# P and the output products in plain float32 on parts of TensorE's array; y and u kept whole

## The chip, the cores and the metric

The kernel runs on one core of one Trainium2 chip. The metric is the device time of one execution in microseconds (us). TensorE does the matrix products, VectorE and ScalarE empty its accumulators (PSUM banks) and do the elementwise work, POOL (GpSimd) helps them, and SP issues nearly all DMAs.

## What is computed

`x` holds 128 graphs of 64 nodes with 512 features; `adj` is one 64x64 mask for all graphs. Per graph (cut to what matters):

```python
z_l, z_g, v = h @ W_lang.T, h @ W_grav.T, h @ W_V.T
A_l = maximum(cosine(z_l, z_l), 0) * not_eye
A_g = exp(-d2(z_g, z_g) / (2 * sigma * sigma)) * not_eye
K = w_l * row_stochastic(A_l * adj) + (1 - w_l) * row_stochastic(A_g * adj)
x = layernorm(x + (K @ v) @ W_O.T)
```

## The kernel before

**Weights.** At the start the products `W_lang.T W_lang`, `W_grav.T W_grav` and `W_V.T W_O.T` are made once. Of the two symmetric ones only the upper triangle is kept, with the diagonal blocks halved (`tri`); the third is `wvo`. With `y = tri x`, the product `x.T y` plus its own transpose gives all inner products of a graph.

**Groups.** The 8192 rows are worked in 16 groups of 8 graphs, 512 rows, as 4 tiles (`t`) of 2 graphs. VectorE transposes a group (`xt_raw`). A float32 value is split in two numbers of a shorter format, float32r: `hi`, written by ScalarE, and `lo`, the rest, by POOL. One float32 product is then three short ones (`three`: hi hi, hi lo, lo hi).

**TensorE's work for a group** (`body` of TensorE, L1174): 8 products `y` (two metrics, four blocks of 128 features, 60 matmuls) and 4 products `u = x wvo` (48 matmuls), all of 512 columns, each into one of four `ring` banks (`fill`, L1114). Then P, the inner products (`inner_products`, L1144): 32 matmuls of 256 columns into `p_banks`. To keep the accuracy with one matmul, its fixed side holds x's hi and lo beside each other (`xt_pair`) and its moving side holds y's hi and lo (`y_both`); ScalarE, VectorE and POOL add the four quarters (`copy_p`, `add_p`, `move_p`, `mix`). From P the kernel matrix K of each graph is made, turned (`k_turned`) and split (`kernel_hi`, `kernel_lo`) into block-diagonal 128x128 matrices. Last come the output products K u (`attend`, L1161): 12 matmuls of 512 columns into two `o_bank` banks, done one group later, between the next group's work.

**Emptying a ring bank** takes two steps: ScalarE writes hi (`take_hi`, L467), VectorE subtracts it from the bank and writes lo (`take_lo`, L763). A bank is free for its next use when lo is written.

**Order.** Every engine's queue is written out by hand: a start, the first two groups, a loop over two groups at a time, and a wind-down for the last two groups (A and B_), in which the output products use p_bank and the ring as well. `add_residual` (L853) adds an output product to the loaded `x_res` and sums rows, ScalarE's `squares` follows, then `normalize` and the store by SP.

Of the kernel before, what the change touches and what calls it, by code (L numbers as in the profile page):

```python
# [25 lines left out]
ALU = mybir.AluOpType  # L26
# [5 lines left out]
P = 128  # L32
EPS = 1e-8
LN_EPS = 1e-5
DMA = 16
# [4 lines left out]
def graph_attention_kernel(  # L40
# [33 lines left out]
    LAST_Y = USES[7]  # L74
# [13 lines left out]
    x_t = x.rearrange("b n d -> (b n) d").rearrange("(g t p) d -> g p t d", t=T, p=P)  # L88
    out_t = out.rearrange("b n d -> (b n) d").rearrange("(g t p) d -> g p t d", t=T, p=P)
# [4 lines left out]
    with ExitStack() as ctx:  # L94
# [6 lines left out]
        def sem(name):  # L101
# [23 lines left out]
        xt_pair = [sb(f"xt_pair{i}", [P, C, T, 2 * P], F32R) for i in range(2)]  # L125
        xt_lo = [pair[:, :, :, N:N + P] for pair in xt_pair]

        y_both = sb("y_both", [P, C, 2, 2, GT], F32R)
        y_hi, y_lo = y_both[:, :, 0], y_both[:, :, 1]

        u_hi = [sb(f"u_hi{i}", [P, T, D], F32R) for i in range(2)]
        u_lo = [sb(f"u_lo{i}", [P, T, D], F32R) for i in range(2)]


        raw = {"lang": x_res[0], "grav": x_res[1], "v": xt_raw, "o": x_in}
        split = {
            "lang": (y_hi[:, :, 0, :], y_lo[:, :, 0, :]),
            "grav": (y_hi[:, :, 1, :], y_lo[:, :, 1, :]),
            "v": (xt_hi[1], u_lo[1]),
        }  # L140
        wo_t_hi, wo_t_lo = u_hi[0], u_lo[0]

        p_sb = sb("p_sb", [P, PAIRS, 2, 2, 2, N])
        p_far = sb("p_far", [P, PAIRS, 2, 2, N])
        p_mix = sb("p_mix", [P, PAIRS, 2, 2, N])
        s_sb = sb("s_sb", [P, 2, T, N])
        p_turned = p_sb[:].rearrange("p b a k h m -> p b (a k h m)").rearrange("p b (s x) -> p b s x", s=2)
# [13 lines left out]
        kt_hi = sb("kt_hi", [P, T, P], F32R)  # L161
        kt_lo = sb("kt_lo", [P, T, P], F32R)
        warm = kt_hi[:].rearrange("p t n -> p (t n)")
# [9 lines left out]
        p_banks = ctx.enter_context(nc.psum_tensor("p_banks", [P, 2 * D], F32))  # L173
        p_bank = [p_banks[:, a * D:(a + 1) * D] for a in range(2)]
# [17 lines left out]
        xt_pair_done = sem("xt_pair_done")  # L192
# [4 lines left out]
        p_ready, p_copied, p_saved = sem("p_ready"), sem("p_copied"), sem("p_saved")  # L197
        p_far_ready, mix_ready = sem("p_far_ready"), sem("mix_ready")
# [9 lines left out]
        kt_hi_done, kt_lo_done = sem("kt_hi_done"), sem("kt_lo_done")  # L208
# [6 lines left out]
        u_raw_done, u_lo_done = sem("u_raw_done"), sem("u_lo_done")  # L215

        Z, A, B_ = G - 3, G - 2, G - 1
        WINDING = ([(A, use) for use in USES[0:9]] +
                   [(B_, use) for use in USES[0:8]] +
                   [(A, use) for use in USES[9:12]] +  # L220
# [8 lines left out]
        def bank_of(i, use, winding=False):  # L229
            return ring[(WINDING.index((i, use)) if winding else USES.index(use)) % RING]  # L230

# [12 lines left out]
        def p_halves():  # L244

            both = p_banks[:].rearrange("p (a s f) -> p s a f", a=2, s=2)
            return both[:, 0], both[:, 1]

        def loads_of(g, parity):

            return DMA // 2 * (g - parity) + DMA
# [18 lines left out]
        def _(sp):  # L270
# [9 lines left out]
            def load_residual(g):  # L280
                sp.dma_start(x_res[g % 2][:], x_t[g]).then_inc(x_res_loaded[g % 2], DMA)

            def store(g):
                for t in range(T):
                    sp.wait_ge(normed, T * g + t + 1)
                    sp.dma_start(out_t[g, :, t, :], x_res[g % 2][:, t, :]).then_inc(stored, DMA)
# [18 lines left out]
            for t in range(T):  # L305
                sp.wait_ge(pool_normed, t + 1)
                sp.dma_start(out_t[A, :, t, :], x_res[0][:, t, :]).then_inc(stored, DMA)
            for t, (done, n) in enumerate(((dve_normed, 1), (dve_normed, 2), (normed, T * A + 1), (normed, T * A + 2))):
                sp.wait_ge(done, n)
                sp.dma_start(out_t[B_, :, t, :], x_res[1][:, t, :]).then_inc(stored, DMA)  # L310
# [3 lines left out]
        def _(pool):  # L314
# [12 lines left out]
            ordered(nc.gpsimd.memset(kt_lo[:].bitcast(F32), 0.0))  # L327
# [18 lines left out]
            def transposed_lo(g, parity, c):  # L346

                pool.wait_ge(xt_hi_done, C * g + c + 1)
                nc.gpsimd.tensor_tensor(xt_lo[parity][:, c], xt_raw[:, c, :].rearrange("p (t n) -> p t n", t=T),  # L349
                                        xt_hi[parity][:, c, :].rearrange("p (t n) -> p t n", t=T),  # L350
                                        ALU.subtract).then_inc(xt_lo_done, 1)
# [3 lines left out]

            def mix(i, pair):

                pool.wait_ge(p_far_ready, PAIRS * i + pair + 1)
                for h in range(2):
                    rows = slice(h * N, (h + 1) * N)  # L360
                    nc.gpsimd.tensor_tensor(p_mix[rows, pair], p_sb[rows, pair, :, :, h, :], p_far[rows, pair],  # L361
                                            ALU.add).then_inc(mix_ready, 1)

                    pool.wait_ge(mix_ready, 2 * (PAIRS * i + pair) + h + 1)
# [7 lines left out]
            def body(i, parity, finish=True, close=True):  # L372
# [7 lines left out]
                mix(i, 0)  # L380
                transposed_lo(i + 1, 1 - parity, 3)
                mix(i, 1)
# [7 lines left out]
            def wind_down():  # L390
                inverse_norms(Z)
                transposed_lo(B_, 1, 0)
                inverse_deviations(Z - 1)
# [3 lines left out]
                mix(A, 0)  # L397
                mix(A, 1)
                inverse_norms(A)
                inverse_deviations(Z)  # L400
                mix(B_, 0)
                mix(B_, 1)
# [14 lines left out]
        def _(act):  # L417
# [40 lines left out]
            def transposed_hi(g, parity, c):  # L458

                act.wait_ge(xt_turned, C * g + c + 1)  # L460
                nc.scalar.copy(xt_hi[parity][:, c, :], xt_raw[:, c, :]).then_inc(xt_hi_done, 1)  # L461
# [5 lines left out]
            def take_hi(i, parity, *use, winding=False):  # L467

                dst = {"y": lambda k, c: y_hi[:, c, k, :],
                       "u": lambda t: u_hi[parity][:, t, :]}[use[0]](*use[1:])  # L470
                hi_of_bank(dst, bank_of(i, use, winding)[:], uses_to(i, use, winding))

            def pair_up(i, parity, c):

                act.wait_ge(xt_hi_done, C * i + c + 1)
                blocks = xt_pair[parity][:, c].rearrange("p t (q n) -> p t q n", n=N)[:, :, 0:4:3, :]
                nc.scalar.copy(blocks, xt_hi[parity][:, c, :].rearrange("p (t q n) -> p t q n", t=T, q=2)
                               ).then_inc(xt_pair_done, 1)

            def copy_p(i, pair, finish=True):  # L480
# [3 lines left out]
                nc.scalar.copy(p_sb[:, pair].rearrange("p a k h m -> p a (k h m)"), p_halves()[0]).then_inc(p_copied, 1)  # L484

            def move_p(i, pair):

                act.wait_ge(p_saved, PAIRS * i + pair + 1)
                for h in range(2):
                    rows, far = slice(h * N, (h + 1) * N), slice((1 - h) * N, (2 - h) * N)  # L490
                    done = nc.scalar.copy(p_far[rows, pair], p_sb[far, pair, :, :, h, :])  # L491
                done.then_inc(p_far_ready, 1)
# [27 lines left out]
            def kernel_hi(g):  # L520
                act.wait_ge(k_crossed, g + 1)
                for h in range(2):
                    rows = slice(h * N, (h + 1) * N)
                    done = nc.scalar.copy(kt_hi[rows, :, rows], k_turned[rows, 1])
                done.then_inc(kt_hi_done, 1)

# [13 lines left out]
            def body(i, parity, finish=True, close=True):  # L540

                def take(*use):
                    take_hi(i, parity, *use)

                take("y", LANG, 3)
                if finish:
                    cross_rows(i - 1)
                    exponential(i - 1)
                take("y", LANG, 0)
                pair_up(i, parity, 0)  # L550
                pair_up(i, parity, 1)
                take("y", GRAV, 0)
                take("y", GRAV, 3)
                if close:
                    normalize(parity, 0, i - 1)
                    normalize(parity, 1, i - 1)
                take("y", LANG, 2)
                take("y", GRAV, 2)
                pair_up(i, parity, 2)
                transposed_hi(i + 1, 1 - parity, 0)  # L560
                take("y", LANG, 1)
                pair_up(i, parity, 3)
                take("y", GRAV, 1)
                if finish:
                    cross_k(i - 1)
                    kernel_hi(i - 1)
                transposed_hi(i + 1, 1 - parity, 1)
                take("u", 0)
                copy_p(i, 0, finish)
                transposed_hi(i + 1, 1 - parity, 2)  # L570
                move_p(i, 0)
                take("u", 1)
                if close:
                    normalize(parity, 2, i - 1)
                transposed_hi(i + 1, 1 - parity, 3)
# [5 lines left out]
                move_p(i, 1)  # L581
                if finish:
                    squares(i - 1, 1 - parity, 1)
                take("u", 2)
                if finish:
                    squares(i - 1, 1 - parity, 2)
# [702 lines left out]
```

## Time and profile before

| | |
|---|---|
| median of 3 runs | 546.31 us (545.73 to 546.42) |
| the profiled execution | 545.96 us, of which the span is 544.10 |
| TensorE busy | 532.3 us, 98% of the span |
| VectorE, ScalarE, POOL busy | 79%, 77%, 31% |
| granted clock of TensorE | 0.997 of full speed |
| chain that ended last | TensorE 89%, VectorE 3%, DMA 3% |

The span runs from the first to the last instruction of the profiled execution. A busy share is a mean over the whole span. The chain of waits is followed back from the last instruction and names the engine that held up the end at each moment.

### The profile page before, as it was taken

What the parts mean: (1) busy time and instruction counts of PE and PEld (TensorE: products, weight loads), DVE (VectorE), ACT (ScalarE), POOL (GpSimd) and SP (SyncE); (2) the same over time, 40 slices, a digit from 0 to 9 for tenths busy, and PEclk for the clock granted to TensorE, in tenths of its full rate; (3) what the DMA queues carried; (4) which work ended last, traced back from release to release, by engine and by line L of the source; (5) the groups of instructions that cost most, each with busy time, mean ns of one, the idle gap of its engine ahead of it and who ended that gap; (6) DMA issues with size and microseconds to landing.
All of it is one profiled execution on the core that took longest, in us unless ns stands there. A gap on an engine that the chain in (4) does not pass through costs nothing.

```text
span 544.1 us, 8894 instructions
## 1 busy us (share of the span) xinstructions
PE 532.3 (98%) x2607; PEld 449.8 (83%) x2607; DVE 430.4 (79%) x1026; ACT 419.7 (77%) x943; POOL 169.8 (31%) x181
## 2 busy tenths in 40 slices
PE   8999999999999999999999999999999999999993
PEld 7978888888888888888888888888888888888881
DVE  4735788878797887878798887879788787978785
ACT  4545676878797887879788787879788787889774
POOL 1032415141422405142331514142240514333204
PEclk9999999999999999999999999999999999999998
DMA  8990708054290918357090927529091734712134
GB/s 303 147 171 2 78 0 78 1 70 164 37 197 0 169 63 112 119 54 178 13 187 31 150 81 72 160 34 197 0 162 69 114 117 55 177 59 96 40 116 155
DMA packets 152246, 54.78 MB, mean 101 GB/s; under 512 B 133796, under 2 KB 133796, under 8 KB 152228
## 3 DMA queue, kind: packets, MB, share of 16 engines
q1 hardware_dynamic: 152064, 54.54, 50.3%
q8 instruction: 8, 0.13, 0.1%
q14 instruction: 10, 0.08, 0.1%
q10 hardware_dynamic: 164, 0.03, 0.0%
HBM read 37.78 MB, written 16.78 MB: 100 GB/s over the span
## 4 chain that ended last, share of the span: by engine, by line
PE 89%; DVE 3%; DMA 3%; SPq 2%; ACT 1%; POOL 0%; issue 0%; ACTq 0%; DVEq 0%
PE ring L1141 68%; PE p_banks L1056 12%; PE o_bank L1056 7%; DMA x_in<-in_x_dram 2%; SPq L277 2%; PE ring L1078 1%; DVE xt_raw L743 1%; DVE y_both L694 1%; DMA x_res<-in_L_gnn_W_lang_dram 1%; DVE x_res L859 1%; PE ring L1056 0%; DVE k_sb L841 0%; POOL xt_pair L349 0%; ACT k_turned L517 0%; PE p_banks L1050 0%
## 5 line engine op out<-in xcount | busy, mean ns | idle before, releaser
L349 POOL TENSOR_TENSOR xt_pair<-xt_raw,xt_hi 128x512 fp32r<-128x512 f32 x64 | 84.2, 1318 | 249.3 <-ACT xt_hi L461 249.1
L1141 PE MATMUL ring<-xt_hi,tri_hi 128*128 128x512 f32 x320 | 124.6, 389 | 0.4 <-DVE y_both L694 0.4
L1141 PE MATMUL ring<-xt_pair,tri_hi 128*128 128x512 f32 x320 | 124.5, 389 | 0.0
L1141 PE MATMUL ring<-xt_hi,tri_lo 128*128 128x512 f32 x320 | 124.5, 389 | 0.0
L694 DVE TENSOR_TENSOR y_both<-ring,y_both 128x512 fp32r<-128x512 f32 x128 | 85.9, 684 | 19.9 <-ACT y_both L425 15.3
L1141 PE MATMUL ring<-wvo_hi,xt_hi 128*128 128x512 f32 x256 | 99.9, 390 | 0.0
L1141 PE MATMUL ring<-wvo_lo,xt_hi 128*128 128x512 f32 x256 | 99.8, 390 | 0.0
L1141 PE MATMUL ring<-wvo_hi,xt_pair 128*128 128x512 f32 x256 | 99.6, 389 | 0.0
L425 ACT CAST y_both<-ring 128x512 fp32r<-128x512 f32 x128 | 72.9, 583 | 31.7 <-PE ring L1141 28.5
L1056 PEld LDWEIGHTS p_banks<-y_both,xt_pair 128*128 128x128 f32 x512 | 67.1, 190 | 5.0 <-DVE y_both L694 1.2
L1141 PEld LDWEIGHTS ring<-xt_hi,tri_hi 128*128 128x128 f32 x320 | 60.1, 188 | 13.2 <-DVE y_both L694 0.8
L1141 PEld LDWEIGHTS ring<-xt_hi,tri_lo 128*128 128x128 f32 x320 | 60.1, 188 | 12.4
L1141 PEld LDWEIGHTS ring<-xt_pair,tri_hi 128*128 128x128 f32 x320 | 60.1, 188 | 12.4
L1056 PE MATMUL p_banks<-y_both,xt_pair 128*128 128x256 f32 x512 | 68.7, 283 | 0.4 <-DVE y_both L694 0.3
L361 POOL TENSOR_TENSOR p_mix<-p_sb,p_far 64x256 f32<-64x256 f32 x64 | 47.0, 734 | 63.3 <-ACT p_far L491 60.8
L1141 PEld LDWEIGHTS ring<-wvo_hi,xt_pair 128*128 128x128 f32 x256 | 48.1, 188 | 10.2
L1141 PEld LDWEIGHTS ring<-wvo_hi,xt_hi 128*128 128x128 f32 x256 | 48.1, 188 | 9.7
L859 DVE SCALAR_TENSOR_TENSOR x_res<-o_bank,x_res 128x512 f32<-128x512 f32 x58 | 39.3, 678 | 21.1 <-PE o_bank L1056 20.1
L1141 PEld LDWEIGHTS ring<-wvo_lo,xt_hi 128*128 128x128 f32 x256 | 48.1, 188 | 9.4
L532 ACT ACTIVATE centred<-x_res,neg_mean 128x512 f32<-128x512 f32 x64 | 46.2, 723 | 5.9 <-DVE neg_mean L862 4.2
L425 ACT CAST u_hi<-ring 128x512 fp32r<-128x512 f32 x64 | 37.4, 584 | 15.0 <-PE ring L1141 14.4
L694 DVE TENSOR_TENSOR u_lo<-ring,u_hi 128x512 fp32r<-128x512 f32 x64 | 43.4, 680 | 6.6 <-ACT u_hi L425 5.8
(129 smaller groups left out, 816.4 us busy)
## 6 DMA issues: line engine op xcount, KB each, us to landing
x_in<-in_x_dram SPq DMA_DIRECT2D x64, 256.0 KB, 5.9
x_res<-in_x_dram SPq DMA_DIRECT2D x16, 1024.0 KB, 5.3
out_dram<-x_res SPq DMA_DIRECT2D x64, 256.0 KB, 3.7
x_res<-in_L_gnn_W_lang_dram SPq DMA_DIRECT2D x4, 256.0 KB, 3.5
x_in<-in_L_gnn_W_O_dram SPq DMA_DIRECT2D x4, 256.0 KB, 4.8
x_res<-in_L_gnn_W_grav_dram SPq DMA_DIRECT2D x4, 256.0 KB, 5.6
xt_raw<-in_L_gnn_W_V_dram SPq DMA_DIRECT2D x4, 256.0 KB, 6.5
mask<-in_adj_dram ACTq DMA_DIRECT2D x2, 16.0 KB, 5.7
```

Of the source, the lines that this page charges most:

```text
L277: sp.dma_start(x_in[q * SQ:(q + 1) * SQ].rearrange("s c (j r) -> s c j r", r=SQ), x_sq[g, q]).then_inc(x_in_loaded, DMA)
L349: nc.gpsimd.tensor_tensor(xt_lo[parity][:, c], xt_raw[:, c, :].rearrange("p (t n) -> p t n", t=T), xt_hi[parity][:, c, :].rearrange("p (t ...
L361: nc.gpsimd.tensor_tensor(p_mix[rows, pair], p_sb[rows, pair, :, :, h, :], p_far[rows, pair], ALU.add).then_inc(mix_ready, 1)
L425: nc.scalar.copy(dst, src).then_inc(ring_hi, 1)
L532: nc.scalar.activation(centred[:], x_res[parity][:, t, :], ACT.Square, bias=neg_mean[:, at + t:at + t + 1], accum_out=sum_sq[:, at + t:at ...
L694: nc.vector.tensor_sub(dst, src, hi).then_inc(ring_lo, 1)
L743: nc.vector.transpose(xt_raw[:, c, :], x_in[:, c, :]).then_inc(xt_turned, 1)
L859: nc.vector.scalar_tensor_tensor(r, o_bank_of(g, t, winding)[:], 1.0, r, ALU.mult, ALU.add, accum_out=row_sum[:, at + t:at + t + 1]).then_ ...
L1056: last = nc.tensor.matmul(dst, lhs_t, rhs, start=n == 0, stop=n == len(terms) - 1)
L1078: done = nc.tensor.matmul(dst, a, b, start=c == m == 0, stop=c == C - 1 and m == 2)
L1141: done = nc.tensor.matmul(dst[:], lhs_t, rhs, start=m == 0, stop=m == len(terms) - 1)
```

## The change

P and the output products take plain float32 operands, without halves. P's fixed side is 64 columns of `xt_raw` (one graph), so that the two graphs of a tile use the two column halves of the array; the output products use its four 64x64 quadrants, the graph choosing the rows and the tile of a pair the columns. y and u are therefore stored once: each ring bank is copied by one engine, which `TAKER` names, and PSUM's sums of quarters, `kernel_hi`, `kernel_lo`, `pair_up` and their buffers go. `xt_raw` is doubled, since P now reads it. An output tile now holds one graph of each of the two tiles of a pair, in the two halves of its partitions, so `x_res` is loaded in four DMAs and stored by another pattern. The orders of all engines are written anew. Its core:

```diff
+    TAKER = dict(zip(USES, ("act", "dve", "act", "act", "act", "dve", "act", "dve", "act", "dve", "act", "dve")))
...
-    x_t = x.rearrange("b n d -> (b n) d").rearrange("(g t p) d -> g p t d", t=T, p=P)
+    x_t = x.rearrange("(g r a h) n d -> g r h a n d", r=PAIRS, a=2, h=2)
...
-        xt_raw = sb("xt_raw", [P, C, GT])
+        xt_raw = [sb(f"xt_raw{i}", [P, C, GT]) for i in range(2)]
...
-        y_both = sb("y_both", [P, C, 2, 2, GT], F32R)
+        y = sb("y", [P, C, 2, GT])
+        u = [sb(f"u{i}", [P, T, D]) for i in range(2)]
...
-                sp.dma_start(x_res[g % 2][:], x_t[g]).then_inc(x_res_loaded[g % 2], DMA)
+                for t in range(T):
+                    sp.dma_start(x_res[g % 2][:, t, :], x_t[g, t // 2, t % 2]).then_inc(x_res_loaded[g % 2], DMA)
...
+            def take(i, parity, *use, winding=False):
+
+                act.wait_ge(ring_ready, uses_to(i, use, winding))
+                nc.scalar.copy(place_of(parity, use), bank_of(i, use, winding)[:]).then_inc(taken["act"], 1)
...
-                nc.scalar.copy(p_sb[:, pair].rearrange("p a k h m -> p a (k h m)"), p_halves()[0]).then_inc(p_copied, 1)
+                nc.scalar.copy(p_mix[:, pair].rearrange("p a k m -> p (a k m)"), p_bank[pair][:, 0:2 * P]
+                               ).then_inc(p_copied, 1)
...
+            def take(i, parity, *use, winding=False):
+
+                dve.wait_ge(ring_ready, uses_to(i, use, winding))
+                nc.vector.tensor_copy(place_of(parity, use), bank_of(i, use, winding)[:]).then_inc(taken["dve"], 1)
...
-            def inner_products(i, parity, t, winding=False):
+            def inner_products(i, parity, t, finish=True, winding=False):
...
+                pair, a = t // 2, t % 2
+                dst = p_bank[pair][:, 0:2 * P].rearrange("p (a k m) -> p a k m", a=2, k=2)
...
+                for c in range(C):
+                    for h in range(2):
+                        tok = slice(t * P + h * N, t * P + (h + 1) * N)
+                        done = nc.tensor.matmul(dst[h * N:(h + 1) * N, a], xt_raw[parity][:, c, tok], y[:, c, :, tok],
+                                                start=c == 0, stop=c == C - 1)
                 done.then_inc(p_ready, 1)
...
+            def attend(g, parity, pair, winding=False, waited=False):
+
+                if not waited:
+                    wait_to_attend(g, pair, winding)
+                for a in range(2):
+                    t = 2 * pair + a
+                    for h in range(2):
+                        rows = slice(h * N, (h + 1) * N)
+                        done = nc.tensor.matmul(o_bank_of(g, 2 * pair + h, winding)[a * N:(a + 1) * N, :],
+                                                k_turned[rows, 1, t, :], u[parity][rows, t, :], start=True, stop=True)
+                done.then_inc(o_ready, 1)
...
+                inner_products(i, parity, 2, finish=finish)
+                inner_products(i, parity, 3, finish=finish)
+                fill(i, parity, "u", 1, ahead_of_last=lambda: wait_before(0))
                 attend_before(0)
-                inner_products(i, parity, 2)
+                fill(i, parity, "u", 2, ahead_of_last=lambda: wait_before(1))
                 attend_before(1)
-                inner_products(i, parity, 3)
-                attend_before(2)
-                fill(i, parity, "u", 2, halfway=lambda: attend_before(3))
                 fill(i, parity, "u", 3)
```

**TensorE, second group, from the last `u 0` product to the middle of the output products.** A row is line, operation, out<-in, shape of the output (partitions first), what it waits for, and a count. Before:

```order
L1056 MATMUL p_banks<-y_both,xt_pair 128x4x64 [waits xt_pair_done,ring_lo]
L1056 MATMUL p_banks<-y_both,xt_pair 128x4x64 x15
L1141 MATMUL ring<-wvo_hi,xt_hi 128x512 [waits ring_lo]
...
L1056 MATMUL o_bank<-u_hi,kt_hi 128x512 [waits kt_lo_done]
L1056 MATMUL o_bank<-u_lo,kt_hi 128x512
L1056 MATMUL o_bank<-u_hi,kt_lo 128x512
L1056 MATMUL p_banks<-y_both,xt_pair 128x4x64 [waits p_saved]
L1056 MATMUL p_banks<-y_both,xt_pair 128x4x64 x7
```

The change:

```order
L1045 MATMUL p_bank<-y,xt_raw 64x128 [waits p_copied]
L1045 MATMUL p_bank<-y,xt_raw 64x128 x15
L1041 REGISTER_ALU
L1045 MATMUL p_bank<-y,xt_raw 64x128 [waits p_copied]
L1045 MATMUL p_bank<-y,xt_raw 64x128 x15
L950 REGISTER_ALU
L1028 MATMUL ring<-wvo_hi,xt_hi 128x512 [waits dve_taken]
...
L1028 MATMUL ring<-wvo_hi,xt_lo 128x512 [waits k_crossed]
L1071 MATMUL o_bank<-u,k_turned 64x512 x4
...
L1028 MATMUL ring<-wvo_hi,xt_lo 128x512 [waits o_added]
L1071 MATMUL o_bank<-u,k_turned 64x512 x4
```

All of P now stands in one piece ahead of `u 1`; each half of the output products is one run of four products, and its wait stands one product earlier, on the last of the `u` product ahead of it.

**VectorE, the loop, from the last y product's emptying to the first residual step** (`x_res,row_sum` is the residual step). Before:

```order
L694 TENSOR_TENSOR y_both<-ring,y_both 128x512 [waits ring_hi]
...
L743 STREAM_TRANSPOSE xt_raw<-x_in 128x512 [waits xt_lo_done]
...
L850 TENSOR_TENSOR kt_lo<-k_turned,kt_hi 64x4x64 [waits kt_hi_done]
...
L694 TENSOR_TENSOR u_lo<-ring,u_hi 128x512 [waits ring_hi]
...
L777 TENSOR_TENSOR p_sb<-p_banks,p_sb 128x512 [waits p_copied]
...
L859 SCALAR_TENSOR_TENSOR x_res,row_sum<-o_bank,x_res 128x512 [waits o_ready]
```

The change:

```order
L697 COPY y<-ring 128x512 [waits ring_ready]
L762 TENSOR_TENSOR k_sb<-att 128x256
...
L764 STREAM_TRANSPOSE k_turned<-k_sb 128x256
L787 TENSOR_TENSOR shift<-neg_mean,rstd 128x4 [waits rstd_ready]
...
L704 TENSOR_TENSOR att<-p_mix,eye 128x256 [waits p_copied]
...
L773 SCALAR_TENSOR_TENSOR x_res,row_sum<-o_bank,x_res 128x512 [waits o_ready]
L775 ISA
L776 TENSOR_SCALAR neg_mean<-row_sum 128x1 [waits o_added]
L773 SCALAR_TENSOR_TENSOR x_res,row_sum<-o_bank,x_res 128x512 [waits o_ready]
```

The subtractions for y, u and the kernel matrix are gone from here, and the transposes of the next group stand earlier; two residual steps follow each other, with the rest of the kernel matrix and the first diagonals ahead of them.

## Rows read from the trace of the kernel before

**Rows 1.** The page: span, busy time of each engine, TensorE's granted clock by slices.

```profile
span 544.1 us, 8894 instructions
...
PE 532.3 (98%) x2607; PEld 449.8 (83%) x2607; DVE 430.4 (79%) x1026; ACT 419.7 (77%) x943; POOL 169.8 (31%) x181
...
PEclk9999999999999999999999999999999999999998
```

**Rows 2.** Windows, one group: length, then busy time (instructions) of each engine, clock.

```profile
core 0: us, PE busy (x) PEld busy (x) DVE busy (x) ACT busy (x) POOL busy (x), PEclk, DMA share, GB/s
100.00:131.09 31.09, 31.09 (x153) 26.36 (x153) 25.75 (x62) 25.46 (x58) 10.12 (x10) 1.00 0.44 102
```

**Rows 3.** The chain through one group: start us, us, engine, tile, line, count.

```profile
421.06 1.91 PE p_banks L1056 x16
422.98 2.75 PE ring L1141 x12
425.72 0.68 PE o_bank L1056 x3
426.40 0.95 PE p_banks L1056 x8
427.36 0.69 PE o_bank L1056 x3
428.05 0.95 PE p_banks L1056 x8
...
431.75 20.40 PE ring L1141 x90
```

**Rows 4.** TensorE's timeline (start us, us), 12.6 to 15.2; one group of its lines (busy, mean ns).

```profile
12.82 0.38 PE L1091 MATMUL o_bank<-scalars,ones_row 1*128 1x2 f32 x2
...
14.06 1.04 PE L1050 MATMUL o_bank<-ident,x_in 128*128 128x128 f32 x8
...
L1050 PE MATMUL o_bank<-ident,x_in 128*128 128x128 f32 x8 | 1.0, 272 | 0.0
```

**Rows 5.** Weight loads, 12.55 to 13.4 (start us, us); groups of loads (busy, mean ns).

```profile
12.45 0.30 PEld L1078 LDWEIGHTS ring<-y_both 128*128 128x128 f32 x2
12.82 0.29 PEld L1091 LDWEIGHTS o_bank<-scalars,ones_row 1*128 1x128 f32 x2
13.13 0.31 PEld L1050 LDWEIGHTS p_banks<-ident,x_in 128*128 128x128 f32 x3
...
L1078 PEld LDWEIGHTS ring<-y_both 128*128 128x128 f32 x96 | 14.4, 189 | 1.6 <-DVE y_both L689 0.5
...
L1091 PEld LDWEIGHTS o_bank<-scalars,ones_row 1*128 1x128 f32 x2 | 0.3, 182 | 0.1
```

**Rows 6.** Groups of instructions on ScalarE, VectorE and POOL (busy, mean ns, idle before).

```profile
L425 ACT CAST y_both<-ring 128x512 fp32r<-128x512 f32 x128 | 72.9, 583 | 31.7 <-PE ring L1141 28.5
...
L477 ACT CAST xt_pair<-xt_hi 128x512 fp32r<-128x512 f32 x64 | 38.4, 621 | 0.0
...
L694 DVE TENSOR_TENSOR y_both<-ring,y_both 128x512 fp32r<-128x512 f32 x128 | 85.9, 684 | 19.9 <-ACT y_both L425 15.3
...
L361 POOL TENSOR_TENSOR p_mix<-p_sb,p_far 64x256 f32<-64x256 f32 x64 | 47.0, 734 | 63.3 <-ACT p_far L491 60.8
```

**Rows 7.** Timeline of the end, 530 to 538.6 us.

```profile
530.93 0.82 ACT L524 CAST kt_hi<-k_turned 64x256 fp32r<-64x256 f32 x2
...
531.78 0.85 DVE L850 TENSOR_TENSOR kt_lo<-k_turned,kt_hi 64x256 fp32r<-64x256 f32 x2 [0.89 <-ACT kt_hi L524]
...
533.76 0.69 DVE L859 SCALAR_TENSOR_TENSOR x_res<-ring,x_res 128x512 f32<-128x512 f32 x1 [0.33 <-PE ring L1056]
...
534.56 0.68 DVE L859 SCALAR_TENSOR_TENSOR x_res<-ring,x_res 128x512 f32<-128x512 f32 x1
...
537.09 0.69 DVE L859 SCALAR_TENSOR_TENSOR x_res<-ring,x_res 128x512 f32<-128x512 f32 x1
```

**Rows 8.** DMA issues: KB each, median us to landing.

```profile
x_res<-in_x_dram SPq DMA_DIRECT2D x16, 1024.0 KB, 5.3
```

More of the change, by code:

```diff
@@ L172, in graph_attention_kernel @@
         ring = [bank(f"ring{i}") for i in range(RING)]
-        p_banks = ctx.enter_context(nc.psum_tensor("p_banks", [P, 2 * D], F32))
-        p_bank = [p_banks[:, a * D:(a + 1) * D] for a in range(2)]
+        p_bank = [bank(f"p_bank{a}") for a in range(2)]
         o_bank = [bank(f"o_bank{a}") for a in range(2)]
@@ L611, in wind_down @@
+                copy_p(A, 0)
+                cross_k(Z)
+                copy_p(A, 1)
                 transposed_hi(B_, 1, 1)
                 transposed_hi(B_, 1, 2)
-                pair_up(A, 0, 2)
-                of_a("y", GRAV, 2)
-                of_a("y", LANG, 1)
-                of_a("y", GRAV, 1)
-                pair_up(A, 0, 3)
-                cross_k(Z)
-                kernel_hi(Z)
+                of_a("u", 0)
+                cross_p(A, 0)
                 transposed_hi(B_, 1, 3)
-                copy_p(A, 0)
@@ L634, in wind_down @@
-                of_b("y", LANG, 0)
-                cross_p(A, 0)
                 squares(Z, 1, 2)
-                pair_up(B_, 1, 3)
                 of_b("y", GRAV, 0)
@@ L844, in mix_kernels @@
                                     k_sb[:].rearrange("p t m -> p (t m)")).then_inc(k_turned_ready, 1)
-            def kernel_lo(g):
-                dve.wait_ge(kt_hi_done, g + 1)
-                for h in range(2):
-                    rows = slice(h * N, (h + 1) * N)
-                    done = nc.vector.tensor_sub(kt_lo[rows, :, rows], k_turned[rows, 1], kt_hi[rows, :, rows])
-                done.then_inc(kt_lo_done, 1)
             def add_residual(g, parity, t, winding=False, at=0):
@@ L1061, in three, with wait_for_bank @@
                 return [(a_hi, b_hi), (a_hi, b_lo), (a_lo, b_hi)]
-            def wait_for_bank(n):
-                pe.wait_ge(ring_lo, n - RING)
+            def wait_for_bank(i, use, finish, winding):
+                if not finish and USES.index(use) < RING:
+                    pe.wait_ge(ring_lo, BEFORE + USES.index(use) + 1 - RING)
+                else:
+                    g, v, late = use_before(i, use, winding)
+                    pe.wait_ge(taken[TAKER[v]], takes_to(g, v, late))
             def wait_for_head_bank(n):
@@ L1149, in inner_products @@
                 if t == 0:
-                    pe.wait_ge(ring_lo, uses_to(i, LAST_Y, winding))
-                    pe.wait_ge(xt_pair_done, C * (i + 1))
-                if t == 2:
-                    pe.wait_ge(p_saved, PAIRS * i + 1)
-                for h in range(2):
-                    dst = p_bank[a].rearrange("p (s k h m) -> p s k h m", s=2, k=2, h=2)[:, :, :, h, :]
-                    tok = slice(t * P + h * N, t * P + (h + 1) * N)
-                    done = product(dst, [(both[:, c, t, h * P:(h + 1) * P], y_both[:, c, :, :, tok])
-                                         for c in range(C)])
+                    for who in ("act", "dve"):
+                        last = [use for use in USES[0:8] if TAKER[use] == who][-1]
+                        pe.wait_ge(taken[who], takes_to(i, last, winding))
@@ L1165, in attend @@
                 if winding and g in O_BANKS:
-                    pe.wait_ge(ring_lo, uses_to(g, ("u", t), True))
-                    if g == A and t >= 2:
-                        pe.wait_ge(p_saved, PAIRS * (B_ + 1))
-                elif t >= 2:
-                    pe.wait_ge(o_added, T * g + t - 1)
-                product(o_bank_of(g, t, winding)[:], three(kt_hi[:, t, :], kt_lo[:, t, :], u_hi[parity][:, t, :],
-                                                           u_lo[parity][:, t, :])).then_inc(o_ready, 1)
+                    for t in (2 * pair, 2 * pair + 1):
+                        pe.wait_ge(taken[TAKER["u", t]], takes_to(g, ("u", t), True))
```

461 lines of the change are left out of this document (178 added, 283 removed).

## The prediction

> **What bounds the kernel now.** I read the page's busy line first, then the windows table, then the chain, and only then single stretches. TensorE is busy for 98% of the span, VectorE for 79%, ScalarE for 77%, at a granted clock of 9 tenths or more nearly everywhere [rows 1]. Busy matmuls overlap their neighbours, so 98% alone proves little. The windows table settles it: in one group of the steady loop TensorE is busy for all 31.09 us, VectorE for 25.75 and ScalarE for 25.46, and the clock is 1.00 [rows 2]. The chain through the same group is TensorE from end to end [rows 3]. So in the loop a change is worth what it does to TensorE's own stream, times 16 groups; what it takes from the other engines is worth nothing by itself.
>
> The chain prices that stream. P is the three pieces on p_banks, 1.91 + 0.95 + 0.95 = 3.81 us for 32 matmuls of 256 columns, 0.12 each. The output products are four pieces on o_bank, two of 0.68 and two of 0.69, 2.74 us for 12 matmuls. The y and u products are the rest, 108 matmuls at 20.40 / 90 = 0.227 each [rows 3]. The change leaves those 108 as they are. It rewrites 6.55 us per group.
>
> **What the new matmuls cost.** P stays at 32 instructions per group, now 128 moving columns of plain float32 on 64 columns of the array. The output products become 8, of 512 columns on 64x64. Three prices are needed.
>
> Passes: the one plain float32 product of before, with the scalars, is a single instruction in the program and two records in the trace [rows 4]. So I count two passes per instruction: 64 for P, 16 for the output products.
>
> Length of a pass: the nearest row is the float32 transposes, 128 columns, (1.04 - 0.272) / 7 = 0.110 us apart [rows 4]. I take 0.110 for a P pass, and four times that, 0.44, for 512 columns. The other end is the 0.227 of a 512-column product as it runs now [rows 3]. A float32 transpose is nearer than a reduced product, hence the upper end. For P the lower end hardly matters: weight loads of 128 columns follow each other at 0.30 - 0.189 = 0.11 us [rows 5], so 64 columns take about 0.055, and 64 loads take 3.5 us in any case.
>
> The Trainium skill (TensorE: Matmul & The Clock Gate, Back-to-back issue gap) puts isolated matmuls at N / 2.4 + 2.5 ns, which is 56 ns for 128 columns. The transposes' row is twice that; by the page's formula the sum below would come out near the last rival's time.
>
> Overlap: whether parts of the array work side by side no row of before shows. The floor is full overlap, two at a time in P (two column halves) and four at a time in the output products (four quadrants); the ceiling is none. I take full overlap, on two grounds in the kernel: the instructions of each group go to distinct quarters, distinct PSUM partitions or banks, with no wait between them, and now the engine already starts one matmul's weight load as the one before it streams (loads are 0.11 apart, products 0.227). It is the weakest step here.
>
> So P takes 64 x 0.110 / 2 = 3.52 us, 0.29 less than now; the output products take 16 x 0.44 / 4 = 1.76 us, 0.98 less. That is 1.27 per group, **20.3 us** in 16 groups.
>
> **What changing the array's shape costs.** The scalars' product uses one row of the array between full-array ones, and the rows around it show gaps. Loads at 12.45 come 0.11 apart, so the third was due at 12.67 and comes at 12.82, 0.15 late; the two at 12.82, 0.29 - 0.182 = 0.108 apart, end their turn at 13.04 and the next comes at 13.13, 0.09 late [rows 5]. To that comes the first product's weight load, which nothing hides: 0.06 to 0.11. I take 0.15 per change of shape; the ends are 0.05 and 0.25. The order shows 2 in the first group, 6 in each of the next 13 and 13 in the wind-down: 93, so **14.0 us** back.
>
> The Trainium skill (TensorEngine Tiling (Array Packing), Key Properties) says that a change of tiling mode drains the engine. The gaps at the scalars agree, 0.15 and 0.09; a kernel that paid none of them would stand 14 us lower.
>
> **The rest of the stream.** Removed elsewhere: five of each group's twelve ScalarE takes at 0.583, the twelve VectorE subtractions at 0.684 (five copies come instead, taken at the same price), four pair_up copies at 0.621, four POOL sums at 0.734 [rows 6], and the halves of the kernel matrix. ScalarE falls by over 5 us per group, VectorE by nearly 5, POOL by 2.9. All of it lies beside TensorE, so I price it at nothing.
>
> New waits that could end on TensorE: (1) P waits for both engines' last y copies. The last y product is followed by u 0, 2.75 us by the row of its twin [rows 3], against a copy of under 0.7. (2) The second half of the output products waits for two residual steps. They take 0.80 each (533.76 to 534.56) [rows 7]; u 2, 2.75 us less its last product, hides them with 0.6 to 0.9 us left. This is the thinnest cover: each 0.5 us lost there would cost 7 us over the loop. (3) ScalarE's copy of u 0 now stands behind cross_p, which stands behind both residual steps; the next group's first product needs it only after u 1, u 2 and u 3, so about 3 us are left. (4) SP issues four loads of 256 KB for one of 1 MB, 48 more issues. The residual of a group is first read a whole group after its load, and that lands 5.3 us after its issue [rows 8]. I price that at nothing.
>
> The end: the last output products now wait for kernel_hi and kernel_lo, 530.93 to 532.63, and their last half for a u subtraction; the residual steps then end at 537.09 + 0.69 = 537.78 [rows 7]. After the change the products can start near 531.2; the first half is ready near 532.3, and four steps of 0.80 end near 535.5. I take **2.0 us** off.
>
> **Sum.** The profiled execution took 545.96 us, 0.35 under the median of the runs shown, with a span of 544.10. 545.96 - 20.3 + 14.0 - 2.0 = **537.7 us**, 1.5% faster. A measurement of this kernel can tell about 0.2% from no change, 1.1 us.
>
> **Rivals.**
>
> *In order, two at a time (slower).* The two passes of one instruction use the same quarter, so the second must wait for the first. If products start strictly in program order, the next quarter starts only when the second pass does. Then a half of the output products runs its 8 passes in 5 steps, 2.2 us, 4.4 per group, 1.66 more than now; P, in pairs, still takes 3.6. Per group +1.46, in sum 23.4 + 14.0 - 0.4 = +37, **583 us**. It decides once fewer than about three passes run side by side in the output products, since 7.04 / 3.1 = 2.28 us would just pay for the changes of shape. For it: TensorE's rows of before follow the program's order throughout. Against it: in no row do neighbours use different quarters. The Trainium skill (TensorE: Matmul & The Clock Gate, The mechanism) states just this rule: matmuls start and end in strict order, and only weight loads are pulled ahead. It speaks against the change, and no run here shows it yet.
>
> *No overlap at all.* P takes 7.04 and the output products 7.04, 7.53 more per group: 120 + 14 + 2 = +136, **682 us**. It also stands for the change not doing what it says.
>
> *Dear changes of shape.* Full overlap, but 0.25 for each change: 23.3 - 20.3 - 2.0 leaves **547 us**, no change to speak of.
>
> *Short passes.* A pass takes 0.227 per 512 columns as now. P is held by its loads at 3.52, the output products take 0.91: 2.12 less per group, -34 + 14 - 2 = -22, **524 us**. The page's gap formula, above, would lead here; the transposes' row speaks against it.
>
> **How the numbers follow.** Forecast 0.45, in order 0.29, none 0.09, dear shapes 0.09 (0.06 of it within 0.2%), short passes 0.06, and 0.02 for a new stall, slower. Moving 0.01 of the forecast's upper tail to no change, faster is 0.50, same 0.07, slower 0.43. The forecast's own range, from 0.05 to 0.25 per change of shape, is 528 to 547. The 80% range must take in short passes and the in-order case, whose shape changes may add some us: 522 to 590; no overlap lies outside.
>
> **What would show it.** Right: P's 64 records per group inside about 3.6 us and each half of the output products inside about 0.9 us; records of different quarters starting within a fraction of a pass; six gaps per group of about 0.15 us; TensorE otherwise without idle time; a group of about 30.7 us. The second half of the output products led by a wait on x_res would show cover (2) gone. Wrong: a half of 2.2 us with starts 0.44 apart (in order), or of 3.5 us (none); a loop that no longer has TensorE on its chain.

## The result, and the profile after

The changed kernel takes 904.53 us (902.28 to 905.27), the kernel before 546.09: 1.656 times as long, 95% interval 1.653 to 1.659. The prediction was 537.7 us, and its range ended at 590.

The page of the changed kernel, to be read beside [rows 1]: span, busy time of each engine, TensorE's granted clock by slices, and the chain that ended last, by engine and by line.

```profile
span 902.9 us, 9358 instructions
...
PE 560.8 (62%) x3183; PEld 426.3 (47%) x3183; DVE 334.0 (37%) x850; ACT 300.0 (33%) x703; POOL 122.3 (14%) x116
...
PEclk9966999979688695968869596986959698786655
...
SPq 48%; DMA 36%; PE 9%; issue 1%; ACT 1%; DVE 1%; ACTq 0%
```

TensorE, busy 98% of the span before, is busy 62% of it now, and no other engine is busier than before: VectorE and ScalarE have lost about 100 and 120 us, as the removed work says they should. So no engine has become the bound. The chain names what has: SyncE's queue and DMA hold 84% of it, TensorE 9%.

What each engine waits for longest in the changed kernel (us in total, times, longest), first TensorE and VectorE, then SyncE's queue.

```profile
DVE x_res L773 <- DMA x_res<-in_x_dram: 323.0, 14, 27.1
...
PE ring L1028 <- DVE x_res L773: 203.8, 11, 19.8
```

```profile
SPq L285 <- DMA out_dram<-x_res: 189.9, 14, 14.2
```

Read from the bottom up, these are one path. L285 loads the residual into x_res, and first waits until the stores from that tile have landed: 189.9 us over 14 groups. VectorE's residual step (L773) then waits for the load, 323.0 us. TensorE's last product of u 2 (L1028) waits for two residual steps, as the second half of the output products behind it must (new wait 2): 203.8 us, up to 19.8 at a time. In the kernel before, TensorE's chain had none of this [rows 3]. TensorE's timeline shows one such place (start us, us; idle time ahead and its end in brackets):

```profile
355.61 0.79 PE L1028 MATMUL ring<-wvo_hi,xt_lo 128*128 128x512 f32 x1 [18.59 <-DVE x_res L773]
356.33 1.99 PE L1071 MATMUL o_bank<-u,k_turned 64*64 64x512 f32 x8
...
361.83 0.39 PE L1028 MATMUL ring<-wvo_hi,xt_lo 128*128 128x512 f32 x1
```

The product behind the wait takes 0.79 us where a later one of the same kind takes 0.39.

The chain of the changed kernel through one group (start us, us, what), from one set of stores to the next:

```profile
362.86 18.66 DMA out_dram<-x_res
...
386.20 5.12 SPq L285
...
396.61 9.24 SPq L280
...
412.49 3.19 SPq L288
...
415.73 18.20 DMA out_dram<-x_res
```

415.73 - 362.86 = 52.9 us for a group of 31.09 before [rows 2]. It is a ring of waits in one queue: the stores of a group must land (18.66), then its loads are issued (L285), then the loads of a later group's input (`load_squares`, L280), then the next stores (L288). The issues themselves are stretched. SyncE's timeline has the four of L280 here, and the same four in the kernel before (start us, us):

```profile
391.36 17.93 SPq L280 DMA_DIRECT2D x_in<-in_x_dram  x4
```

```profile
300.70 5.92 SPq L277 DMA_DIRECT2D x_in<-in_x_dram  x4
```

So the slow residual loads are paid in the queue behind them: 17.93 us for 5.92, though the input's own transfers are unchanged. Why are the transfers slow? Two stretches of the changed kernel, columns as in [rows 2]: TensorE idle; and the next group under way, while only stores are in flight.

```profile
345.00:352.00 7.00, 0.00 (x0) 0.00 (x0) 0.00 (x0) 0.00 (x0) 0.00 (x0) 0.50 0.18 51
364.00:380.00 16.00, 16.00 (x93) 13.23 (x93) 10.38 (x24) 7.98 (x19) 3.70 (x3) 1.00 0.13 51
```

With only stores in flight, the 16 DMA engines are busy for 0.13 of the time: 0.13 x 16 = 2.1 engines. The mean hides no bursts: in 14.4 of these 16 us the trace has exactly two packets in flight, and in the rest three. A tile is now stored as 2 x 64 rows of 512, where it was 128 rows; the outermost dimension is 2. At 51 GB/s one tile of 256 KB takes 5.1 us, and eight per group (four loads, four stores) 41 us, more than a group of 31.09. That is my estimate from these rows. The Trainium skill (DMA: Bandwidth & Descriptors, Why a DMA increments its semaphore by 16 and not by 1) states a rule that gives this: a transfer runs on the largest number of engines, up to 16, that divides the slowest dimension (longer than 1) of both its sides. With 128 rows on the one side and 2 x 64 x 512 on the other that makes 2, and the trace agrees with 2.1.

TensorE's granted clock is 0.50, the lower of its two levels (1.2 of 2.4 GHz), in the stretch in which it idles, and 1.00 in the other; the page's clock line has fives and sixes among nines. Work just behind an idle stretch still runs slowly, as the 0.79 and 1.99 us above show, so busy time rises too: the changed kernel's records are busy for 560.8 us, and those of the first experiment, the same 3183, for 527.6. Of the 362.5 us between the two spans (902.9 - 540.4), 33.2 are longer work of TensorE and the rest its idle time. This longer work is an effect of the stalls and hardly a cause of the loss, since TensorE holds only 9% of the chain.

### The profile page after: what moved, and what is told of

The parts are those of the page before. It is cut to its first block, busy times and chain, and to the rows that moved or that the text cites. A ratio compares the mean times of both kernels' runs of the same rounds, so it can differ in the third digit from the quotient of the medians.

```text
span 902.9 us, 9358 instructions
## 1 busy us (share of the span) xinstructions
PE 560.8 (62%) x3183; PEld 426.3 (47%) x3183; DVE 334.0 (37%) x850; ACT 300.0 (33%) x703; POOL 122.3 (14%) x116
## 4 chain that ended last, share of the span: by engine, by line
SPq 48%; DMA 36%; PE 9%; issue 1%; ACT 1%; DVE 1%; ACTq 0%
DMA out_dram<-x_res 29%; SPq L280 22%; SPq L285 17%; SPq L288 9%; PE ring L1028 7%; DMA x_res<-in_x_dram 7%; PE ring L963 1%; PE p_bank L1045 1%; DMA x_in<-in_x_dram 1%; ACT x_res L504 0%; PE o_bank L1071 0%; PE p_bank L969 0%; DVE x_res L773 0%; ACT centred L499 0%; PE p_bank L931 0%
## 5 line engine op out<-in xcount | busy, mean ns | idle before, releaser
L1028 PE MATMUL ring<-wvo_hi,xt_lo 128*128 128x512 f32 x256 | 107.8, 421 | 203.8 <-DVE x_res L773 203.8
L773 DVE SCALAR_TENSOR_TENSOR x_res<-o_bank,x_res 128x512 f32<-128x512 f32 x58 | 39.9, 688 | 323.1 <-DMA x_res<-in_x_dram 298.2
L355 POOL TENSOR_TENSOR xt_lo<-xt_raw,xt_hi 128x512 fp32r<-128x512 f32 x64 | 82.2, 1287 | 554.8 <-ACT xt_hi L450 554.8
L1028 PEld LDWEIGHTS ring<-wvo_hi,xt_lo 128*128 128x128 f32 x256 | 52.1, 204 | 220.1 <-DVE x_res L773 208.5
L1028 PE MATMUL ring<-xt_hi,tri_hi 128*128 128x512 f32 x320 | 126.3, 395 | 32.0 <-ACT y L459 32.0
L1028 PE MATMUL ring<-xt_hi,tri_lo 128*128 128x512 f32 x320 | 125.7, 393 | 0.0
L1028 PE MATMUL ring<-xt_lo,tri_hi 128*128 128x512 f32 x320 | 125.7, 393 | 0.0
L1028 PE MATMUL ring<-wvo_hi,xt_hi 128*128 128x512 f32 x256 | 111.6, 436 | 0.0
L1028 PE MATMUL ring<-wvo_lo,xt_hi 128*128 128x512 f32 x256 | 104.3, 407 | 0.0
L1028 PEld LDWEIGHTS ring<-xt_hi,tri_hi 128*128 128x128 f32 x320 | 60.8, 190 | 47.4 <-ACT y L459 32.4
L1028 PEld LDWEIGHTS ring<-wvo_hi,xt_hi 128*128 128x128 f32 x256 | 51.4, 201 | 43.8 <-issue 33.4
L1028 PEld LDWEIGHTS ring<-xt_lo,tri_hi 128*128 128x128 f32 x320 | 60.9, 190 | 12.6
L1028 PEld LDWEIGHTS ring<-xt_hi,tri_lo 128*128 128x128 f32 x320 | 60.8, 190 | 12.8
L459 ACT COPY y<-ring 128x512 f32<-128x512 f32 x80 | 45.6, 586 | 48.1 <-PE ring L1028 46.7
L1045 PE MATMUL p_bank<-y,xt_raw 128*64 128x128 f32 x1024 | 59.6, 274 | 0.0
L674 DVE STREAM_TRANSPOSE xt_raw<-x_in 128x512 f32<-128x512 f32 x64 | 43.1, 698 | 42.5 <-DMA x_in<-in_x_dram 39.9
L1045 PEld LDWEIGHTS p_bank<-y,xt_raw 128*64 128x64 f32 x1024 | 55.5, 137 | 6.5 <-issue 6.5
L1028 PEld LDWEIGHTS ring<-wvo_lo,xt_hi 128*128 128x128 f32 x256 | 52.0, 203 | 9.6
L504 ACT ACTIVATE x_res<-x_res,shift,rstd 128x512 f32<-128x512 f32 x58 | 45.5, 811 | 1.9 <-DVE shift L787 1.6
```

The costliest lines, as they stand in the source:

```text
L355: nc.gpsimd.tensor_tensor(xt_lo[parity][:, c, :], xt_raw[parity][:, c, :], xt_hi[parity][:, c, :], ALU.subtract).then_inc(xt_lo_done, 1)
L459: nc.scalar.copy(place_of(parity, use), bank_of(i, use, winding)[:]).then_inc(taken["act"], 1)
L504: nc.scalar.activation(x_res[parity][:, t, :], x_res[parity][:, t, :], ACT.Identity, scale=rstd[:, at + t:at + t + 1], bias=shift[:, at + ...
L674: nc.vector.transpose(xt_raw[g_parity][:, c, :], x_in[:, c, :]).then_inc(xt_turned, 1)
L773: nc.vector.scalar_tensor_tensor(r, o_bank_of(g, t, winding)[:], 1.0, r, ALU.mult, ALU.add, accum_out=row_sum[:, at + t:at + t + 1]).then_ ...
L1028: done = nc.tensor.matmul(dst[:], lhs_t, rhs, start=m == 0, stop=m == len(terms) - 1)
```

## The experiments

Theory A: the transfers' outermost dimension of 2 is the whole loss, and behind it TensorE's new stream is nearly as predicted. Rivals are in the expectations. Ratios are to the kernel before, measured beside each.

**Each transfer as two of 64 rows.** Loads (and stores likewise), with the counts that are waited for doubled:

```diff
-  sp.dma_start(x_res[g % 2][:, t, :], x_t[g, t // 2, t % 2])
+  for a in range(2):
+      sp.dma_start(x_res[g % 2][a * N:(a + 1) * N, t, :], x_t[g, t // 2, t % 2, a])
```

> The change, but every load and store of an output tile is issued as two transfers of 64 rows (one for each half of the partitions) in place of one transfer of 2 x 64 rows. Theory A (the shape of the transfers holds the loop: one of 2 x 64 rows keeps 2 of 16 DMA engines busy): the loop is TensorE's again. From the change's own profile, P takes 3.84 us and each half of the output products 1.2 us with their changes of shape, a group 30.8 us; 536 to 541 us in all. Theory B (the order of SP's queue holds the loop, squares, stores, wait, loads, whatever the shape): 128 more transfers to issue, no faster than the change, 880 to 950. Theory C (the new orders of the engines leave TensorE waiting even with fast transfers): 560 or more, with TensorE waits on x_res left in the loop.

541.84 us (541.36 to 542.25), ratio 0.9916 (0.9902 to 0.993). Its page, then its chain through one group:

```profile
span 540.4 us, 9486 instructions
...
PE 527.6 (98%) x3183; PEld 412.8 (76%) x3183; DVE 333.8 (62%) x850; ACT 299.9 (55%) x703; POOL 122.7 (23%) x116
...
PEclk9999999999999999999999999999999999999997
...
PE 97%; DVE 1%; ACT 0%; ACTq 0%; issue 0%; DVEq 0%
```

```profile
302.15 1.02 PE o_bank L1075 x8
303.17 2.96 PE ring L1032 x12
306.13 1.02 PE o_bank L1075 x8
307.15 19.28 PE ring L1032 x84
326.43 3.65 PE p_bank L1049 x64
330.08 2.94 PE ring L1032 x12
333.02 1.02 PE o_bank L1075 x8
```

The whole loss is gone, and theories B and C, which put it down to SyncE's order or to the new orders of the engines, fall; the time is 0.84 us over the range that I gave. TensorE is on the chain from end to end again, at full clock, and a group takes 333.02 - 302.15 = 30.87 us. P (3.65) and the two halves of the output products (1.02 each) answer to the 3.81 and 2.74 of [rows 3].

**The kernel before with the new transfers alone.** Its arithmetic is untouched; only x_t, out_t and their transfers are those of the change.

```diff
-  sp.dma_start(x_res[g % 2][:], x_t[g])
+  for t in range(T):
+      sp.dma_start(x_res[g % 2][:, t, :], x_t[g, t // 2, t % 2])
-  sp.dma_start(out_t[g, :, t, :], x_res[g % 2][:, t, :])
+  sp.dma_start(out_t[g, t // 2, t % 2], x_res[g % 2][:, t, :])
```

> The kernel before, with the change's load and store patterns of 2 x 64 rows alone (four loads per group). TensorE's work, buffers and orders are those of before; the residual and the output rows then belong to other graphs than the products. Theory A: eight transfers per group of 128 packets of 84 ns on two engines, 5.4 us each, one after the other, 43 us and some 9 us of SP's other work, so a group of about 52 us: 830 to 910 us. Theories B and C: 546 to 560, as the time would come from the new orders.

916.29 us in one run. Its page and its longest wait of SyncE's queue:

```profile
span 914.6 us, 8942 instructions
...
SPq 54%; DMA 31%; PE 10%; issue 1%; DVE 1%; ACT 0%; ACTq 0%; DVEq 0%
```

```profile
SPq L282 <- DMA out_dram<-x_res: 189.6, 14, 13.7
```

The same wait, 189.6 against 189.9 us, without any of the new matmuls. The time is 6 us over my range for theory A and far from the 546 to 560 of the others: the loss belongs to the transfers alone.

**Loads alone, stores alone.** Each takes one half of the first edit: in the one only the loads are split, in the other only the stores.

> The change with the loads alone issued as two transfers of 64 rows; the stores keep 2 x 64 rows. Theory A: the four stores take 21.5 us, then their landing, eight load issues and the squares, about 34 us a group: 550 to 640 us. Theory B: as the change, 880 or more.

> The change with the stores alone issued as two transfers of 64 rows; the loads keep 2 x 64 rows. Theory A: the four loads take 21.5 us and the squares stand behind them in the two busy rings, about 34 us a group: 550 to 640 us. Theory B: as the change, 880 or more.

637.65 us with the stores left slow, 643.70 with the loads left slow, one run each (ratios to 546: 1.17 and 1.18). Each is about 100 us over the 541.84 with neither; the two together cost 363. The second is just over the range that I gave. Both still stall: with slow stores the chain's stores come 403.85 - 368.35 = 35.5 us apart.

```profile
368.35 18.48 DMA out_dram<-x_res
403.85 18.54 DMA out_dram<-x_res
```

The four issues of L280 in SyncE's queue, first with slow stores, then with slow loads:

```profile
391.91 5.91 SPq L280 DMA_DIRECT2D x_in<-in_x_dram  x4
```

```profile
416.22 17.87 SPq L280 DMA_DIRECT2D x_in<-in_x_dram  x4
```

So the slow loads are what stretches these issues. Mending the loads takes about 17 us out of the ring of 52.9 (L280 from 17.93 to 5.91, L285 from 9.78 to 5.02), mending the stores about 16 (their landing from 18.66 to 2.4). Either way some 36 us are left, 5 more than TensorE's group of 30.87; with neither mended it is 22 more. The two halves add up in the one queue, and only what exceeds TensorE's group shows.

**Two quarters for four.** From the first experiment's kernel. Each output product is made from the first graph's rows, so that both column halves use the same row half of the array:

```diff
-  rows = slice(h * N, (h + 1) * N)
+  rows = slice(0, N)
```

> The kernel of e1_halves_apart, but all output products read the first 64 rows of k_turned and u, so that each half of them uses two quarters of the array in place of four; the products of the second graphs of each tile are left out and those of the first ones done twice. Four passes of 0.43 us then stand in each quarter in place of two. If the quarters work side by side (as the records of the first run read), each half takes 0.85 us longer, 1.7 us a group, 27 us in all: about 569 us, TensorE still without idle time. If the four ran one after the other anyway, whatever their quarter, the time stays at 542.

567.54 us in one run. Its chain, a half of the output products before and behind the twelve products of u:

```profile
313.28 1.87 PE o_bank L1075 x8
315.15 2.94 PE ring L1032 x12
318.10 1.87 PE o_bank L1075 x8
```

1.87 for 1.02 is 0.85 us more per half; 32 halves make 27.2, and 567.54 - 541.84 = 25.7 were measured. The sum alone would also fit passes half as long that overlap half as much. The weight loads of one half settle it, here and then in the first experiment:

```profile
313.69 0.15 PEld L1075 LDWEIGHTS o_bank<-u,k_turned 64*64 64x64 f32 x2 [0.28 <-issue]
314.12 0.15 PEld L1075 LDWEIGHTS o_bank<-u,k_turned 64*64 64x64 f32 x2 [0.28 <-issue]
```

```profile
302.08 0.21 PEld L1075 LDWEIGHTS o_bank<-u,k_turned 64*64 64x64 f32 x8 [0.35 <-issue]
```

With two quarters these loads come in pairs, 314.12 - 313.69 = 0.43 us apart, and the product records start in pairs 0.43 apart too. With four, the products start in fours: four within 0.02 us of 302.08, the other four 0.48 later. So a pass takes about 0.43 us, and a half some 0.85 with four quarters and 1.70 with two, with 0.17 left in either for the change of shape: all four work side by side.

**One change of shape fewer, and two more.** From the first experiment's kernel. In the one the first half of the output products comes right behind P, so that one change of shape (from 128x64 to 64x64) stands where two stood; in the other P's second half comes in the middle of u's second chunk, in a place of its own:

```diff
+  wait_before(0)
   inner_products(i, parity, 3, finish=finish)
-  fill(i, parity, "u", 1, ahead_of_last=lambda: wait_before(0))
   attend_before(0)
-  fill(i, parity, "u", 2, ahead_of_last=lambda: wait_before(1))
+  fill(i, parity, "u", 1, ahead_of_last=lambda: wait_before(1))
   attend_before(1)
+  fill(i, parity, "u", 2)
```

```diff
-  inner_products(i, parity, 2, finish=finish)
-  inner_products(i, parity, 3, finish=finish)
+  def second_pair():
+      inner_products(i, parity, 2, finish=finish)
+      inner_products(i, parity, 3, finish=finish)
-  fill(i, parity, "u", 1, ahead_of_last=lambda: wait_before(0))
+  fill(i, parity, "u", 1, halfway=second_pair, ahead_of_last=lambda: wait_before(0))
```

> The kernel of e1_halves_apart with the first half of the output products right behind P, ahead of u 1, so that a group has 5 changes of the array's shape in place of 6. Theory A (a change of shape costs about 0.18 us: 0.09 before the first weight load, some 0.16 inside the run and 0.11 behind it, for two changes): 13 groups save 0.18 each, 2.3 us, about 539.5 us, ratio 0.987. Rival: it costs nothing by itself, or the earlier products wait for the kernel matrix: 541.8 or more, and TensorE waits on k_turned.

> The kernel of e1_halves_apart with P's second pair of tiles moved into the middle of u 1, so that a group has 8 changes of shape in place of 6 (all 14 groups of the start and the loop). Theory A: 14 x 2 x 0.18 = 5.0 us more, about 547 us, ratio 1.001. Rival (changes cost nothing by themselves): 541.8.

538.26 us (538.11 to 538.56), ratio 0.9856 (0.984 to 0.9871); and 546.98 (546.3 to 548.2), ratio 1.0011 (1.0001 to 1.0021). The chain of the first, P and the first half now in one row behind the other:

```profile
323.94 3.65 PE p_bank L1049 x64
327.58 1.02 PE o_bank L1075 x8
328.60 2.94 PE ring L1032 x12
331.54 1.02 PE o_bank L1075 x8
```

and of the second, with P in two pieces of half the length, among u's products:

```profile
302.03 1.90 PE p_bank L1049 x32
303.93 1.58 PE ring L1032 x6
...
333.27 1.90 PE p_bank L1049 x32
```

Groups: 331.54 - 300.92 = 30.62 us with five changes (the half before begins at 300.92), 30.87 with six, 333.27 - 302.03 = 31.24 with eight. Two more cost (31.24 - 30.87) / 2 = 0.18 each; one fewer gives 0.25, and 538.26 stands 1.2 us under the 539.5 that I expected from 0.18. Where these pieces stand in TensorE's order moves the kernel from a gain of 1.4% to none. The version with five has the lowest time of those that I ran, 1.4% under the kernel before.

**The same transfers, dimensions in another order.** From the version with five changes. A load holds one half (64 rows) of two tiles, 64 outermost; the stores likewise, except for the last two tiles of all.

```diff
-  for t in range(T):
+  for r in range(PAIRS):
       for a in range(2):
-          sp.dma_start(x_res[g % 2][a * N:(a + 1) * N, t, :], x_t[g, t // 2, t % 2, a])
+          sp.dma_start(x_res[g % 2][a * N:(a + 1) * N, 2 * r:2 * r + 2, :],
+                       x_t[g, r, :, a].rearrange("h n d -> n h d"))
```

> The version with five changes of shape per group, with loads and stores of the same size and number as in the changed kernel (four of 256 KB a group each way, 128 rows of 2 KB, in two blocks of 64 rows in memory), but with the dimensions in another order: 64 rows outermost, then the two tiles, where the changed kernel has the 2 halves outermost. At the end eight issues instead of twelve or so for the last stores. Theory A (the outermost dimension of a transfer sets on how many DMA engines it runs, 2 against 16): a load lands in about 5 us as one of 256 KB does for the weights and the squares, TensorE's loop has no wait for it, and the time is that of the version it is made from, 538.3 us, or up to 2 us under it by the shorter issue at the end: 536.3 to 538.6. Rival D (it is the size of 256 KB, or the two blocks in memory, that makes a transfer slow, and halving them is what helped): each transfer keeps its 5 us on two engines, eight take some 40 us a group, and the time is 850 to 950 us.

538.76 us (538.43 to 539.12), ratio 0.9864 (0.9847 to 0.988). Transfers of this kernel: issues, KB each, median us to landing.

```profile
x_res<-in_x_dram SPq DMA_DIRECT2D x64, 256.0 KB, 4.4
out_dram<-x_res SPq DMA_DIRECT2D x62, 256.0 KB, 3.8
```

As many loads and stores, of the same 256 KB, as in the changed kernel, but for the last tiles; and the stall is gone, with TensorE on 97% of the chain. The two blocks of 64 rows lie next to each other in memory here, and have 64 rows between them in the changed kernel. That gap does not make a transfer slow either: in the kernel before, the four rows that a load brings to one partition lie 256 KB apart (`x_t` in the change), and the load lands in 5.3 us [rows 8]. So it is the outermost dimension, not the size nor the blocks: rival D falls. The shorter issue at the end brought nothing: 538.76 stands 0.2 us over the range I gave, and its interval overlaps that of the version with five changes. The last issues take 3.02 us here and 5.49 there, but start at 531.92 instead of 529.03, since the pair of tiles ahead of them is stored only when both are ready.

## Why the prediction was wrong, step by step

**The step that failed** is the fourth of the new waits: "SP issues four loads of 256 KB for one of 1 MB, 48 more issues ... I price that at nothing." It rested on [rows 8], a load that lands 5.3 us after its issue. That row is of a transfer of 128 rows. I carried its landing time over to a transfer of 2 x 64 rows, counted issues, and did not price the dimensions of the new pattern, though the diff of the change shows them (`g r h a n d`, `a` of 2); and the stores, whose pattern changed too, I did not price at all. Eight transfers at 5.1 us are an estimated 41 us for a queue whose group lasts 31, and the group measured 52.9. With "a new stall" at a chance of 0.02, this was the case that came true. The rivals all looked for the danger on TensorE.

**Bound.** "In the loop a change is worth what it does to TensorE's own stream" holds only while the other queues have room. I did not look at the room of SyncE's queue. With the transfers mended it holds: the chain of the first experiment is 97% TensorE.

**Passes and their length.** Two passes per plain float32 instruction: P has 64 records, a half of the output products 8 (chain of the first experiment). P in two pieces takes 2 x 1.90 for 3.65 in one, so about 0.15 of a piece belongs to the change of shape, and P itself takes about 3.50 us against 3.52 predicted; a half takes about 0.85 against 0.88. The lengths are right. That a pass of P is 0.11 long is not shown by this alone, as the weight loads by themselves would take 3.5 us, as the prediction said.

**Overlap.** Full, as taken: shown by the two quarters that take twice as long, and by the products that start in fours. The in-order rival and the one without overlap fall, and so does that of short passes, whose halves would take 0.455. What failed in the in-order rival is that it let the second pass of one quarter hold up the first of the next: a half's 8 records fit in 1.02 us, four first and then four second ones. The order of starts that the Trainium skill states (TensorE: Matmul & The Clock Gate, The mechanism) is not contradicted by that, since each four start one behind the other, within 0.02 us. What arranges the passes so, no run here tells.

**Changes of shape.** Taken as 0.15; 0.18 measured from eight and six, 0.25 from six and five. 93 x 0.03 = 2.8 us too little. The Trainium skill says that a change of tiling mode drains TensorE (TensorEngine Tiling (Array Packing), Key Properties). The trace agrees that such a change costs time, 0.18 us and more.

**The rest of the stream.** The removed copies, subtractions and sums were worth nothing, as said: VectorE and ScalarE are idle for 38% and 45% of the first experiment, with TensorE at 98%. Covers (1) to (3) held there, with no wait of TensorE for x_res. In the changed kernel the stall enters at cover (2), the thinnest, as the sign that I gave for it said (a wait on x_res ahead of the second half), and the loop no longer has TensorE on its chain, which was the last sign of being wrong; what made it was not the steps but the load under them.

**The end.** 2.0 us was too much. In the first experiment the last residual step ends at 531.85, and the span 8.55 us behind it; before, the span ends 544.1 - 537.78 = 6.3 behind [rows 7]. Eight stores are issued there, in 5.49 us, where the kernel before has four in 3.10.

```profile
531.17 0.68 DVE L777 SCALAR_TENSOR_TENSOR x_res<-ring,x_res 128x512 f32<-128x512 f32 x1
...
532.72 5.49 SPq L291 DMA_DIRECT2D out_dram<-x_res  x8
```

Together: 541.84 against 537.7 is 4.1 us. The changes of shape make 2.8 of it and the stores at the end 8.55 - 6.3 = 2.2; the passes, some 0.08 us a group shorter than taken, give about 1.3 back, and the remaining 0.4 is not accounted for. So TensorE's side of the sum was off by 0.8%, in part by luck, as its errors go both ways, and the term priced at nothing by 363 us.

## What to carry to other kernels

When a change rewrites the view through which a tile is loaded or stored, read the dimensions of the new transfer, and above all the outermost one, before counting bytes or issues: here 2 for 64 or 128 cost 363 us of 904. Price each rewritten transfer as a term of its own, and add up what its queue must carry per group against the length of a group. Small float32 products on parts of the array paid here, with 1.4% at best, though each change of the array's shape costs about 0.2 us, so products of one shape belong side by side.

## What the runs showed of the hardware

- A transfer of 2 x 64 rows of 2 KB moves 51 GB/s on 2.1 of 16 DMA engines; the same bytes with 64 outermost land in 4.4 us and stop nothing.
- Four 64x64 quarters of the array run plain float32 products of 512 columns fully side by side: about 0.85 us for 8 passes, 1.70 on two quarters, 0.43 a pass.
- Issues of one queue wait behind slow transfers: four loads of an unchanged pattern took 17.93 us to issue behind loads of 2 x 64 rows, and 5.91 behind loads of 64.
- TensorE's granted clock fell to 0.50 in stalls of some 20 us, and single products behind one took 0.79 and 0.63 us for 0.39. TensorE's busy time is 33 us longer than without the stalls, 560.8 for 527.6.
